# First loads of a one-core transformer block in another order, x and y tiles moved in one transfer where their rows are one run, first statistics ahead of the selection matrix

## The chip, the cores and the metric

The kernel runs on 1 core of one Trainium2 chip. The metric is the device time of one execution in microseconds (us); lower is better. The time of the kernel before is 1021.23 us, the median of 3 runs (1020.6 to 1021.32).

## What is computed

x has 4 batches of 1024 rows with 256 channels. A condition vector per batch sets the scale and shift of each layer norm and the gates. Four stages follow each other, and every weight has a bias:

```
m = silu(mod) @ w_ada + b_ada                       # 9 pieces: shift, scale, gate of three stages
h = _ln(x) * (1 + sc_msa) + sh_msa
x = x + g_msa * self_attn(h)                        # A: windows of 128 rows after a roll by 64, 16 heads
h = _ln(x) * (1 + sc_mca) + sh_mca
x = x + g_mca * topk_cross_attn(h, context)         # B: 77 keys, the best 16 of each row
h = _ln(x) * (1 + sc_mlp) + sh_mlp
x = x + g_mlp * (silu(a) * b @ w_m2 + b_m2)         # C: a, b = halves of h @ w_m1 + b_m1, 1024 wide
out = x + cross_attn(ada_ln(x), ada_ln(context))    # D: second layer, 77 keys, plain softmax
```

The roll by 64 rows makes each window of stage A start 64 rows late: window t of a batch holds rows 64 + 128t to 191 + 128t of that batch, and its last window holds the last 64 rows and the first 64.

## The kernel before

The 4096 rows are cut into 32 tiles of 128 rows, each one window of stage A; 8 tiles make a batch. Each tile goes through the stages A, B, C and D. The stages of different tiles overlap: in round i stage A works on tile i, stage B on tiles i-2 to i-4, stage C on i-4 and i-5, stage D on i-5 to i-7. The order of the work is written out by hand for each engine, in a part `fill()` for the first 8 rounds, a part `body(i)` for the middle and a part `drain()` for the end. Engines and transfers meet through semaphores alone.

What matters for the start:

- SP (SyncE) issues every transfer of the kernel, one behind the other. `load_weights` (L276) loads an array and counts up a semaphore `ld[...]`; `load_x(t)` (L290) loads one x tile as two transfers of 64 rows each into a buffer of two tiles; `store_y(t)` (L295) waits for the finished tile (`yd_ok`) and stores it as two transfers of 64 rows. `write_tables` (L328 to L331) writes the rows of gates and biases to a table in memory, and `read_tables` (L335) reads them back spread over all 128 partitions (`gate`, `gate_b`). `move_input(t)` (L321, L324) turns a normalised tile by way of memory.
- ACT (ScalarE) first waits for `ld["cond"]`, the condition vector `condT` of 4 KB, and computes its silu, `scT`, counting up `silu_done`.
- PE (TensorE) starts with `set_up_modulation(0)` (L1985): 16 small matmuls of `scT` with the first 512 KB of `w_mod`. It waits for `silu_done` and for `ld["mod_a"]`. Then come `transpose_h(0, "A")` (L2053) of the first normalised tile, `project_q` (L2064), `set_up_gates` (L1995, which needs `w_gate`), `project_k` (L2075), `set_up_bias` (L2043), modulation 1 (L1985 again), `scores_a` (L2095) and so on.
- DVE (VectorE) waits for `zeroed` (the memsets of POOL), then builds the selection matrix `sel` from `ident` (`set_up_rows`, L1292, which waits for all three transfers of `ld["small"]`: ident, cols and mask4), then takes the statistics of the first tile (`statistics(0, "A")`, L1368 and L1372, which waits for `x_load`).
- POOL (GpSimd) makes the reciprocal root from the statistics (L494 to L499), and ACT normalises the tile with it (`normalise`, L808). Behind the root of tile 0, POOL's order is `add_bias(0, "A")` (L519), which waits for `table_in[0]`, the two reads of `read_tables(0)`, and only then the root of tile 1. ACT's order is `key_blocks(0)`, `set_up_keys("B")` (L784), `normalise(1, "A")`, `values(0)` and `exponentials_a(0, ...)` (L859), for which the matmuls L2125 wait.

The waits for x and y count transfers: 32 on `x_load` for each tile of a buffer, 32 on `y_out` for each tile stored. In `body(i)` SP stores tile i-9, loads tile i and turns the input of tile i-1.

Of the kernel before, what the change touches and what calls it, by code (L numbers as in the profile page):

```python
# [12 lines left out]
P = 128  # L13
# [3 lines left out]
TPB = LEN // P  # L17
# [47 lines left out]
def block_kernel(nc, a, out):  # L65
    ctx = ExitStack()
    with ctx:
# [172 lines left out]
        def batch(t):  # L240
            return t // TPB
# [17 lines left out]
        def first(t):  # L259
            return t == 0  # L260

        def last(t):
            return t == TILES - 1

# [9 lines left out]
        def _(sp):  # L274
            def load_weights(dst, src, s):
                sp.dma_start(dst, src).then_inc(ld[s], 16)  # L276

            x_blocks = a["x"].rearrange("b (u p) c -> (b u) p c", p=SHIFT)
            out_blocks = out.rearrange("b (u p) c -> (b u) p c", p=SHIFT)
            PER = LEN // SHIFT  # L280

            def halves(t):
                return 2 * t + 1, batch(t) * PER + (2 * t + 2) % PER

            def load_x(t):
                if t >= X_COPIES:
                    sp.wait_ge(xn_ok["A"], t + 1 - X_COPIES)
                    sp.wait_ge(xg_ok["A"], t + 1 - X_COPIES)
                for n, u in enumerate(halves(t)):
                    sp.dma_start(X["A"][n * SHIFT:(n + 1) * SHIFT, t % X_COPIES, :], x_blocks[u]).then_inc(x_load[t % X_COPIES], 16)  # L290

            def store_y(t):
                sp.wait_ge(yd_ok, t + 1)
                for n, u in enumerate(halves(t)):
                    sp.dma_start(out_blocks[u], Y[n * SHIFT:(n + 1) * SHIFT, :]).then_inc(y_out, 16)  # L295

            def set_up_flat(s, part):
                if part == 0:
# [91 lines left out]
            def drain():  # L390
# [8 lines left out]
                store_y(TILES - 2)  # L399
                store_y(TILES - 1)  # L400

            load_weights(condT[:], a["condT"], "cond")
            load_weights(ident[:], a["ident"], "small")
            load_x(0)
            load_weights(w_mod[:, :, 0:4 * P], a["w_mod"][:, :, 0:4 * P], "mod_a")
            load_weights(cols[:], a["cols"], "small")
            load_weights(mask4[:], a["mask4"], "small")
            load_weights(w_qkv[:], a["w_qkv"], "qkv")
# [16 lines left out]
            for i in range(FILL, TILES):  # L425
                body(i)
            drain()
            sp.wait_ge(y_out, 32 * TILES)

        @block.gpsimd  # L430
        def _(pool):
# [68 lines left out]

            def add_bias(t, s):
                if s == "A":
                    pool.wait_ge(x_load[t % X_COPIES], 32 * (t // X_COPIES) + 32)
                else:
                    pool.wait_ge(x_in[s], t + 1)
                if t >= X_COPIES:
                    if s == "C":
                        pool.wait_ge(x_in["D"], t + 1 - X_COPIES)
                    elif s == "D":
                        pool.wait_ge(yd_ok, t + 1 - X_COPIES)  # L510
                    else:
                        pool.wait_ge(x_in[NEXT[s]], t + 1 - X_COPIES)
                if first(t):
                    n = min(LN[s], 2)
                    pool.wait_ge(table_in[n], 48 if n == 2 else 32)
                    if s in "CD":
                        pool.wait_ge(pad_ok["D"], 2)
                bias = bp_row[:] if s == "D" else gate_b[:, LN[s], batch(t), :]
                g.tensor_tensor(XG[s][:, t % X_COPIES, :], X[s][:, t % X_COPIES, :], bias, ALU.add).then_inc(xg_ok[s], 1)  # L519
# [767 lines left out]
        def _(dve):  # L1287
# [74 lines left out]

            def statistics(t, s):
                if s == "A":
                    dve.wait_ge(x_load[t % X_COPIES], 32 * (t // X_COPIES) + 32)
                else:
                    dve.wait_ge(x_in[s], t + 1)
                v.bn_stats(ST[s][:, t % 2, :], X[s][:, t % X_COPIES, :]).then_inc(stats[s], 1)  # L1368
                if not first(t):
                    dve.wait_ge(rstd[s], 4 * t)  # L1370
                dve.wait_ge(stats[s], 2 * t + 1)
                v.bn_aggr(MV[s][:], ST[s][:, t % 2, :]).then_inc(stats[s], 1)  # L1372
# [135 lines left out]
            def residual(t, s):  # L1508
                dve.wait_ge(y_ps[s], t + 1)
                dve.wait_ge(xg_ok[s], t + 1)  # L1510
                y = late_bank(t, f"{s}.Y")[:, 0:CH]
                if s == "D":
                    if not first(t):
                        dve.wait_ge(y_out, 32 * t)
                    v.tensor_tensor(Y[:], y, XG[s][:, t % X_COPIES, :], ALU.add).then_inc(yd_ok, 1)
                    return
                nxt = NEXT[s]
                if t >= X_COPIES:
                    dve.wait_ge(xn_ok[nxt], t + 1 - X_COPIES)
                    dve.wait_ge(xg_ok[nxt], t + 1 - X_COPIES)  # L1520
                if first(t) and s == "B":
                    dve.wait_ge(pad_ok["D"], 2)
                v.tensor_tensor(X[nxt][:, t % X_COPIES, :], y, XG[s][:, t % X_COPIES, :], ALU.add).then_inc(x_in[nxt], 1)
# [14 lines left out]
                v.tensor_tensor(TMP[:], bank("C.dn0")[:, 0:CH], gate_mlp[:, batch(t), :], ALU.mult).then_inc(tmp_ok, 1)  # L1538

            def fill():  # L1540
                statistics(0, "A")
                set_up_modulation(0)
                spread_value_bias()
                set_up_gate()
# [216 lines left out]
            def drain():  # L1761
# [193 lines left out]
                residual(TILES - 2, "D")  # L1955
                residual(TILES - 1, "D")

            dve.wait_ge(zeroed, ZEROED)
            set_up_rows()
            fill()  # L1960
# [633 lines left out]
```

## Time and profile before

| | |
|---|---|
| time, median of 3 runs | 1021.23 us |
| the profiled execution's own time | 1018.24 us |
| its span, from the first to the last instruction | 1016.4 us |
| PE busy | 964.7 us (95%) |
| PE weight loads busy | 848.7 us (84%) |
| DVE busy | 851.5 us (84%) |
| ACT busy | 783.2 us (77%) |
| POOL busy | 682.6 us (67%) |
| mean granted TensorE clock | 0.982 of full |
| x tiles loaded, y tiles stored | 64 transfers of 64 KB each |

The profiled execution took 1018.24 us, which is 2.99 us under the median of the three runs; 1.84 us of it lie outside the span. The page of the profile says how busy each engine was; the views by stage, by time and by wait say where the span is spent. The trunk of the work, from about 240 us to 900 us, is full on PE; the first 140 us and the last 30 us are not.

### The profile page before, as it was taken

How to read it: one execution, taken by the hardware profiler on the slowest of the kernel's cores; microseconds unless marked ns; L12 is line 12 of the kernel's file. 1: busy time of each engine (PE TensorE's matmuls, PEld its weight loads, DVE VectorE, ACT ScalarE, POOL GpSimd, SP SyncE). 2: the span in 40 equal slices, each digit the busy share in tenths (PEclk: the TensorE clock that was granted, in tenths of full speed). 3: DMA queues.
4: the chain of work that ended last, by engine and by line, in shares of the span. 5: the costliest groups of instructions: out<-in, count | busy, mean ns of one | idle time of the engine just before them, and what ended most of it. 6: DMA issues, size and time to landing. Idle time of an engine off the chain costs nothing.

```text
span 1016.4 us, 33157 instructions
## 1 busy us (share of the span) xinstructions
PE 964.7 (95%) x10878; PEld 848.7 (84%) x10878; DVE 851.5 (84%) x4268; ACT 783.2 (77%) x1679; POOL 682.6 (67%) x1090
## 2 busy tenths in 40 slices
PE   6776899999999999999999999999999999999996
PEld 3564688889998888899998888898999888887784
DVE  1477989989999989999999999999999999889643
ACT  1244688888888888888888888888888888887764
POOL 1157356866777777677777777676777777677753
PEclk9777999999999999999999999999999999999999
DMA  8355400000111110000010101000111110000000
GB/s 277 72 92 88 146 17 13 12 19 22 23 23 23 23 23 21 10 22 19 23 23 23 24 22 23 18 12 18 23 23 23 23 23 18 17 7 7 7 7 16
DMA packets 72947, 33.69 MB, mean 33 GB/s; under 512 B 57312, under 2 KB 69753, under 8 KB 72138
## 3 DMA queue, kind: packets, MB, share of 16 engines
q1 hardware_dynamic: 72778, 31.57, 13.2%
q8 instruction: 89, 1.46, 0.6%
q14 instruction: 80, 0.66, 0.2%
HBM read 22.64 MB, written 8.91 MB: 31 GB/s over the span
## 4 chain that ended last, share of the span: by engine, by line
PE 84%; DVE 5%; issue 4%; POOL 4%; ACT 2%; DMA 0%; SPq 0%; DVEq 0%; POOLq 0%; ACTq 0%
PE ps L2188 22%; PE ps L2199 10%; PE ps L2064 8%; PE ps L2177 8%; PE ps L2150 7%; PE ps L2166 7%; PE ps L2136 4%; PE ps L2095 3%; PE ps L2112 3%; PE ps L2075 3%; PE ps L2125 3%; PE ps L2085 2%; PE ps L2053 2%; PE ps L1985 1%; DVE mx_A L1386 1%
## 5 line engine op out<-in xcount | busy, mean ns | idle before, releaser
L2188 PE MATMUL ps<-hT_C,w_m_sb 128*128 128x128 f32 x2048 | 264.4, 278 | 1.3 <-DVE hidden_C L1529 0.8
L2188 PEld LDWEIGHTS ps<-hT_C,w_m_sb 128*128 128x128 f32 x2048 | 247.5, 192 | 13.7 <-issue 7.1
L908 ACT ACTIVATE silu_C<-ps,cols_sb 128x128 f32<-128x128 f32 x256 | 93.6, 368 | 80.4 <-PE ps L2188 76.1
L2199 PE MATMUL ps<-w_m_sb,hidden_C 128*128 128x256 f32 x512 | 121.1, 379 | 0.0
L575 POOL TENSOR_TENSOR p_B<-p_B,rc_B 128x616 f32<-128x616 f32 x64 | 77.8, 1217 | 56.7 <-DVE p_B L1447 56.2
L1439 DVE MATCH_REPLACE8 scores_left_B<-mx_B,scores_left_B 128x77 f32<-128x77 f32 x512 | 107.7, 223 | 0.0
L1435 DVE MATCH_REPLACE8 scores_left_B<-mx_B,scores_B 128x77 f32<-128x77 f32 x512 | 107.2, 223 | 0.0
L2199 PEld LDWEIGHTS ps<-w_m_sb,hidden_C 128*128 128x128 f32 x512 | 92.4, 190 | 9.9
L1386 DVE TENSOR_REDUCE mx_A<-ps 128x8 f32<-128x1024 f32 x64 | 75.5, 1220 | 27.8 <-PE ps L2095 27.8
L1529 DVE SCALAR_TENSOR_TENSOR hidden_C<-ps,cols_sb,silu_C 128x128 f32<-128x128 f32 x256 | 83.4, 337 | 10.6 <-ACT silu_C L908 10.3
L535 POOL TENSOR_TENSOR p_B<-scores_B,mx_B 128x616 f32<-128x616 f32 x64 | 78.5, 1227 | 15.0 <-DVE mx_B L1433 13.7
L575 POOL TENSOR_TENSOR p_D<-scores_D,rc_D 128x616 f32<-128x616 f32 x63 | 77.0, 1225 | 16.3 <-DVE rc_D L1484 9.4
L540 POOL TENSOR_TENSOR scores_D<-scores_D,mx_D 128x616 f32<-128x616 f32 x62 | 76.5, 1234 | 10.2 <-DVE mx_D L1506 10.1
L1437 DVE MAX8 mx_B<-scores_left_B 128x8 f32<-128x77 f32 x512 | 79.1, 222 | 0.1
L1433 DVE MAX8 mx_B<-scores_B 128x8 f32<-128x77 f32 x512 | 75.6, 224 | 1.5 <-ACT scores_B L881 1.4
L859 ACT ACTIVATE pT_A<-ps 128x1024 f32<-128x1024 f32 x64 | 63.5, 1069 | 7.2 <-PE ps L2112 7.1
L1447 DVE SCALAR_TENSOR_TENSOR p_B<-scores_left_B,p_B 128x616 f32<-128x616 f32 x64 | 63.4, 991 | 6.2 <-ACT p_B L887 3.5
L843 ACT ACTIVATE kblk_A<-ps,kb_bias,mask_sb 128x128 f32<-128x128 f32 x128 | 48.1, 457 | 23.4 <-PE ps L2075 18.0
L583 POOL TENSOR_TENSOR x_D<-xg_C,tmp_C 128x256 f32<-128x256 f32 x32 | 24.6, 767 | 51.4 <-DVE tmp_C L1538 51.1
L901 ACT COPY pT_D<-ps 128x512 f32<-128x512 f32 (+1 forms) x96 | 49.3, 519 | 8.5 <-PE ps L2150 6.7
L2150 PE MATMUL ps<-ident_sb,p_B 128*128 128x128 f32 x320 | 50.4, 288 | 2.7 <-POOL p_B L575 2.5
L2150 PE MATMUL ps<-ident_sb,p_D 128*128 128x128 f32 x320 | 50.1, 273 | 0.5 <-POOL p_D L575 0.3
(187 smaller groups left out, 2542.0 us busy)
## 6 DMA issues: line engine op xcount, KB each, us to landing
x_A<-in_x SPq DMA_DIRECT2D x64, 64.0 KB, 2.3
out<-y_D SPq DMA_DIRECT2D x64, 64.0 KB, 2.1
xn_turned<-xn_blocks_A SPq DMA_DIRECT2D x124, 32.0 KB, 2.0
xn_A<-xn_turned SPq DMA_DIRECT2D x31, 128.0 KB, 2.1
w_m_sb<-in_w_m SPq DMA_DIRECT2D x3, 1024.0 KB, 6.2
w_mod_sb<-in_w_mod SPq DMA_DIRECT2D x2, 1024.0 KB, 10.2
gate_b<-row_tables SPq DMA_DIRECT2D x3, 512.0 KB, 5.3
gate<-row_tables SPq DMA_DIRECT2D x2, 512.0 KB, 4.4
```

Source lines behind the costliest of these rows:

```text
L575: g.tensor_tensor(where, src, rc, ALU.mult).then_inc(n_ok[s], 1)
L908: sc.activation(SA[:, j, :], bank(f"C.up{j}")[:, 0:P], ACT.Silu, bias=col("bm1_a", j)).then_inc(sa_ok, 1)
L1386: v.tensor_reduce(MXA[:, :, :, c], wide[:, :, c * 2 * P:(c + 1) * 2 * P].rearrange("p g (j k) -> p g j k", j=2), AX.X, ALU.max).then_inc(m ...
L1435: ins = v.match_replace(R[:, h, :], MXB[:, h, 0:8], S["B"][:, h, :], LOW)
L1437: ins = v.max(MXB[:, h, 8:16], R[:, h, :])
L1439: ins = v.match_replace(R[:, h, :], MXB[:, h, 8:16], R[:, h, :], LOW)
L1529: v.scalar_tensor_tensor(out=G[:, t % G_COPIES, j, :], in0=bank(f"C.up{j}")[:, P:2 * P], scalar=col("bm1_b", j), in1=SA[:, j, :], op0=ALU. ...
L2064: ins = mm(late_bank(t, f"{s}.q")[:, c * P:(c + 1) * P], w[:, k, c * P:(c + 1) * P], HT[s][:, t % HT_COPIES[s], k, :], start=(k == 0), sto ...
L2150: ins = nc.tensor.transpose(late_bank(t, f"{s}.PT{k}")[:, (n - lo) * P:(n - lo + 1) * P], PR[s][:, n * P:(n + 1) * P], ident[:])
L2177: ins = mm(late_bank(t, f"{s}.Y")[:, 0:CH], OT[s][:, k, :], w, start=(k == 0), stop=(k == KC - 1))
L2188: ins = mm(bank(f"C.up{j}")[:, half * P:(half + 1) * P], w_m1[:, k, m:m + P], HT["C"][:, t % HT_COPIES["C"], k, :], start=(k == 0), stop=( ...
L2199: ins = mm(bank("C.dn0")[:, 0:CH], G[:, t % G_COPIES, j, :], w_m2[:, j, :], start=(j == 0), stop=(j == HJ - 1))
```

## The change

SP's first transfers stand in another order: the first part of `w_mod` is first, then `condT`, then x tile 0, then `ident`, `cols` and `mask4`. Before, it was `condT`, `ident`, x tile 0, `w_mod`, `cols`, `mask4`. All that comes behind keeps its order.

A tile of x is loaded, and a tile of y stored, in one transfer of 128 rows where its rows follow each other in memory: for the first 7 tiles of each batch. The last tile of each batch has its two halves at two places and keeps two transfers. The waits count accordingly (`loaded`, `stored`).

On DVE `statistics(0, "A")` stands ahead of the wait for the memsets and of `set_up_rows`.

```diff
+        def parts(t):
+            row = t * P + SHIFT
+            if t % TPB < TPB - 1:
+                return [(0, P, row)]
+            return [(0, SHIFT, row), (SHIFT, P, batch(t) * LEN)]
+        def loaded(t):
+            return 16 * sum(len(parts(u)) for u in range(t % X_COPIES, t + 1, X_COPIES))
+        def stored(t):
+            return 16 * sum(len(parts(u)) for u in range(t + 1))
...
-                for n, u in enumerate(halves(t)):
-                    sp.dma_start(X["A"][n * SHIFT:(n + 1) * SHIFT, t % X_COPIES, :], x_blocks[u]).then_inc(x_load[t % X_COPIES], 16)
+                for lo, hi, row in parts(t):
+                    sp.dma_start(X["A"][lo:hi, t % X_COPIES, :], x_rows[row:row + hi - lo]).then_inc(x_load[t % X_COPIES], 16)
...
-                for n, u in enumerate(halves(t)):
-                    sp.dma_start(out_blocks[u], Y[n * SHIFT:(n + 1) * SHIFT, :]).then_inc(y_out, 16)
+                for lo, hi, row in parts(t):
+                    sp.dma_start(out_rows[row:row + hi - lo], Y[lo:hi, :]).then_inc(y_out, 16)
...
+            load_weights(w_mod[:, :, 0:4 * P], a["w_mod"][:, :, 0:4 * P], "mod_a")
             load_weights(condT[:], a["condT"], "cond")
+            load_x(0)
             load_weights(ident[:], a["ident"], "small")
-            load_x(0)
-            load_weights(w_mod[:, :, 0:4 * P], a["w_mod"][:, :, 0:4 * P], "mod_a")
             load_weights(cols[:], a["cols"], "small")
...
-                    dve.wait_ge(x_load[t % X_COPIES], 32 * (t // X_COPIES) + 32)
+                    dve.wait_ge(x_load[t % X_COPIES], loaded(t))
...
-                        dve.wait_ge(y_out, 32 * t)
+                        dve.wait_ge(y_out, stored(t - 1))
...
             def fill():
-                statistics(0, "A")
                 set_up_modulation(0)
...
+            statistics(0, "A")
             dve.wait_ge(zeroed, ZEROED)
             set_up_rows()
             fill()
```

The order of SP, the queue that issues all transfers, at the start of the program. Before:

```order
L276 DMA condT_sb<-in_condT 128x8
L276 DMA ident_sb<-in_ident 128x128
L290 DMA x_A<-in_x 64x256 x2
L276 DMA w_mod_sb<-in_w_mod 128x2x512
L276 DMA cols_sb<-in_cols 128x54
L276 DMA mask_sb<-in_mask 128x4
L276 DMA w_qkv_sb<-in_w_qkv 128x1536
L290 DMA x_A<-in_x 64x256 x2
L276 DMA w_gate_sb<-in_w_gate 128x1536
```

And with the change (its lines are numbered some 11 to 15 higher):

```order
L291 DMA w_mod_sb<-in_w_mod 128x2x512
L291 DMA condT_sb<-in_condT 128x8
L301 DMA x_A<-in_x 128x256
L291 DMA ident_sb<-in_ident 128x128
L291 DMA cols_sb<-in_cols 128x54
L291 DMA mask_sb<-in_mask 128x4
L291 DMA w_qkv_sb<-in_w_qkv 128x1536
L301 DMA x_A<-in_x 128x256
L291 DMA w_gate_sb<-in_w_gate 128x1536
```

`w_mod` moved from behind four transfers to the front, `condT` from first to second, and each x tile became one issue.

The order of DVE at the start. Before:

```order
L1292 TENSOR_REDUCE sel<-ident_sb 128x32
L1368 BN_STATS st_A<-x_A 128x6
L1372 BN_AGGR mv_A<-st_A 128x2
L1324 SCALAR_TENSOR_TENSOR scaleT<-ps,cols_sb 128x8
L1324 SCALAR_TENSOR_TENSOR shiftT<-ps,cols_sb 128x8
```

And with the change:

```order
L1379 BN_STATS st_A<-x_A 128x6
L1383 BN_AGGR mv_A<-st_A 128x2
L1303 TENSOR_REDUCE sel<-ident_sb 128x32
L1335 SCALAR_TENSOR_TENSOR scaleT<-ps,cols_sb 128x8
L1335 SCALAR_TENSOR_TENSOR shiftT<-ps,cols_sb 128x8
```

The two instructions of the statistics moved ahead of the one that builds `sel`; nothing else on DVE moved.

The order of SP in the middle of the program, where tiles are stored and loaded. With the change:

```order
L306 DMA out<-y_D 64x256 x2
L301 DMA x_A<-in_x 128x256
L332 DMA xn_turned<-xn_blocks_A 64x4x32 x4
L335 DMA xn_A<-xn_turned 128x256
L306 DMA out<-y_D 128x256
L301 DMA x_A<-in_x 128x256
```

Before, each `out<-y_D` and each `x_A<-in_x` there read `64x256 x2`; the first row here is the last tile of a batch, which keeps its two transfers. PE, ACT and POOL have the same order in both kernels.

## Rows read from the trace of the kernel before

**Rows 1.** Busy time by stage: length, PE, PEld, DVE, ACT, POOL, PEclk, DMA, GB/s

```profile
8.00:30.00 22.00, 19.45 (x86) 12.24 (x87) 6.04 (x21) 3.54 (x9) 1.23 (x5) 0.88 0.87 290
...
240.00:900.00 660.00, 659.91 (x7744) 593.64 (x7744) 600.13 (x3065) 559.34 (x1204) 480.71 (x762) 1.00 0.09 20
```

**Rows 2.** The chain in order of time, first 60 us: start, us, what

```profile
2.90 4.12 DMA w_mod_sb<-in_w_mod
...
7.16 3.54 PE ps L1985 x16
10.70 0.54 PE ps L2053 x2
...
14.20 4.47 PE ps L1995 x8
...
47.73 1.95 PE ps L1985 x16
```

**Rows 3.** DMA issues of the first 18 us: KB, us from issue to landing

```profile
condT_sb<-in_condT SPq DMA_DIRECT2D x1, 4.0 KB, 1.7
w_mod_sb<-in_w_mod SPq DMA_DIRECT2D x1, 512.0 KB, 4.1
cols_sb<-in_cols SPq DMA_DIRECT2D x1, 27.0 KB, 3.5
w_gate_sb<-in_w_gate SPq DMA_DIRECT2D x1, 768.0 KB, 6.9
w_qd_sb<-in_Wq SPq DMA_DIRECT2D x1, 256.0 KB, 14.3
```

**Rows 4.** Timeline of SP's queue: start, us, engine, line, transfer

```profile
0.74 0.39 SPq L276 DMA_DIRECT2D condT_sb<-in_condT  x1
...
1.65 1.21 SPq L290 DMA_DIRECT2D x_A<-in_x  x2
2.90 0.60 SPq L276 DMA_DIRECT2D w_mod_sb<-in_w_mod  x1
3.55 0.60 SPq L276 DMA_DIRECT2D cols_sb<-in_cols  x1
...
6.31 0.58 SPq L276 DMA_DIRECT2D w_gate_sb<-in_w_gate  x1
...
12.63 0.43 SPq L276 DMA_DIRECT2D w_qd_sb<-in_Wq  x1
```

**Rows 5.** Timeline, 0 to 11 us, ACT and DVE; the wait ahead in brackets

```profile
2.41 0.21 ACT L1280 ACTIVATE scT<-condT_sb 128x8 f32<-128x8 f32 x1 [0.40 <-DMA condT_sb<-in_condT]
...
7.53 0.37 DVE L1292 TENSOR_REDUCE sel<-ident_sb 128x32 f32<-128x128 f32 x1 [7.53 <-DMA mask_sb<-in_mask]
7.82 0.42 DVE L1368 BATCH_NORM_STATS2 st_A<-x_A 128x6 f32<-128x256 f32 x1
...
9.88 0.60 ACT L808 ACTIVATE xn_A<-x_A,neg_mean_A,rstd_A 128x256 f32<-128x256 f32 x1 [7.25 <-POOL neg_mean_A L499]
```

**Rows 6.** Timeline, 25 to 35 us: the table's way to POOL and ACT

```profile
25.05 0.26 SPq L331 DMA_DIRECT2D row_tables<-bias_rows  x1
...
27.36 0.35 SPq L335 DMA_DIRECT2D gate<-row_tables  x1
...
32.88 0.73 POOL L519 TENSOR_TENSOR xg_A<-x_A,gate_b 128x256 f32<-128x256 f32 x1 [22.89 <-DMA gate_b<-row_tables]
...
33.93 0.93 ACT L784 ACTIVATE kT_B<-ps,cols_sb 128x308 f32<-128x308 f32 x2 [12.15 <-PE ps L2009]
...
34.60 0.19 POOL L499 TENSOR_TENSOR neg_mean_A<-ve_A,rstd_A 128x1 f32<-128x1 f32 x1
```

**Rows 7.** Busy time by stage, columns as in rows 1, around the clock's first fall

```profile
25.00:31.00 6.00, 5.58 (x28) 3.91 (x27) 2.68 (x6) 0.00 (x0) 0.00 (x0) 0.50 0.48 132
...
31.50:38.00 6.50, 3.59 (x41) 2.59 (x41) 3.41 (x5) 4.04 (x7) 2.44 (x6) 1.00 0.10 31
```

**Rows 8.** Timeline, the last finished tile of y

```profile
1012.93 0.42 DVE L1515 TENSOR_TENSOR y_D<-ps,xg_D 128x256 f32<-128x256 f32 x1 [4.26 <-PE ps L2177]
```

More of the change, by code:

```diff
@@ L276, in load_weights @@
                 sp.dma_start(dst, src).then_inc(ld[s], 16)
[L278 to L283, printed above, removed]
+            x_rows = a["x"].rearrange("b l c -> (b l) c")
+            out_rows = out.rearrange("b l c -> (b l) c")
             def load_x(t):
@@ L427, in _ @@
             drain()
-            sp.wait_ge(y_out, 32 * TILES)
+            sp.wait_ge(y_out, stored(TILES - 1))
         @block.gpsimd
@@ L502, in add_bias @@
                 if s == "A":
-                    pool.wait_ge(x_load[t % X_COPIES], 32 * (t // X_COPIES) + 32)
+                    pool.wait_ge(x_load[t % X_COPIES], loaded(t))
                 else:
```

## The prediction

> **What bounds the kernel now.** I read the busy time by stage first. From 240 to 900 us PE is busy for 659.91 of 660 us at the full granted clock [rows 1]. Nothing that spares SP an issue can shorten that part, unless PE waited for it, and it does not. So the change can pay only where PE is not full: at the start and at the end.
>
> At the start I read the chain of waits in order of time. It begins with SP issuing four transfers (condT, ident, two halves of x), then w_mod, which is issued at 2.90 us and lands 4.12 us later, at 7.02. PE's first matmuls, L1985, start at 7.16 and take 3.54 us; the transposes L2053 follow at 10.70, the gates L1995 at 14.20 [rows 2]. The reader is to see that PE is released by the landing of w_mod, while silu had long been done (2.41 + 0.21 = 2.62 us) [rows 5]. From there the chain stays on PE, with short steps on DVE and ACT, up to about 34.9 us. There a second chain meets it. SP writes the last row of the table at 25.05, can read it back from 27.36, and POOL waits for `gate_b` until 32.88, then makes the root of tile 1, done at 34.60 + 0.19 = 34.79. ACT finishes kT_B at 33.93 + 0.93 = 34.86 and goes on with the normalising that needs this root [rows 6]. The two chains arrive 0.07 us apart. So whatever the start gains is kept only as far as both move.
>
> **The change, part by part.**
>
> *w_mod first.* It is issued at SP's first slot, 0.74 us [rows 4], instead of 2.90: 2.16 us earlier. Nothing stands ahead of it. With its own 4.12 us it lands at 4.86.
>
> *condT second.* It is issued one w_mod issue later, at 0.74 + 0.60 + 0.05 = 1.39. Alone it landed in 1.7 us [rows 3], which would be 3.1. But it now stands behind 512 KB. The nearest row is cols, a small transfer that stood directly behind w_mod: issued at 3.55, landed 3.5 us later, at 7.05, so 0.03 us behind w_mod [rows 3, 4]. The mask, one further small transfer behind, ended DVE's wait at 7.53, 0.5 behind w_mod [rows 5]. So condT lands between 3.1 (it passes w_mod) and 5.4 (0.5 behind); I take 4.95, by cols. Silu takes 0.21 and its hand-over some 0.1, so PE starts at 5.25. The bounds of PE's start are 5.00 (w_mod alone, with the 0.14 that PE took before) and 5.7. The gain at PE's start is 7.16 - 5.25 = 1.9 us, between 1.5 and 2.16.
>
> The Trainium skill ("DMA: Bandwidth & Descriptors", section "Queues, rings and completion order") says that a transfer's count lands only after every earlier write of the same DMA engine. By that rule condT cannot pass w_mod and the start is 5.25; by the row of condT alone it would be 5.00. The rule speaks against this order by 0.25 us, and the row of cols agrees with it.
>
> *x tile 0 and the statistics.* x is issued third, at 1.39 + 0.39 + 0.05 = 1.83. One issue of 128 rows replaces two that took 1.21 together [rows 4]; I take 0.6 for it, the bounds are 0.6 and 1.2. Its 128 KB go behind w_mod; at the 290 GB/s of 8 to 30 us [rows 1] they need 0.45 us, so x lands at about 5.5 with the delay of landing. From the start of the statistics to the end of the normalising it took 9.88 + 0.60 - 7.82 = 2.66 us [rows 5]. With the statistics first on DVE, that gives a normalised tile at 8.2. PE's matmuls L1985 end at 5.25 + 3.54 = 8.79, so the transposes do not wait. Before, the tile was ready at 10.48 and PE at 10.70, 0.2 us apart. Had `sel` kept its place, the statistics would have waited for the mask (about 6.0 to 6.5) and for 0.3 us of `sel`, and the tile would be ready at 9.0 to 9.5, up to 0.7 us after PE. So the move on DVE is worth nothing by itself and guards 0.2 to 0.7 us of the gain. `sel` itself is first used near 19.6 us and has cover.
>
> *The transfers behind.* All bytes are the same. Before, w_mod and the mask were through by 7.0 to 7.4. Now w_mod is through at 4.86, and 225 KB (condT, x, ident, cols, mask) take 0.8 us more at 290 GB/s: 5.7. So the stream behind moves by about 1.3 us. It cannot move less than 0.6, the one x issue saved ahead of it, nor more than the 2.16 of w_mod. w_gate landed at 6.31 + 6.9 = 13.2 and was needed at 14.20 [rows 2 to 4]; now 11.9 against 12.3. The margin shrinks from 1.0 to 0.4 us and holds; at the bound of 0.6 it would cost 0.3.
>
> *The table chain.* DVE's last bias row moves with PE, 1.9 us, so SP issues the last table row at 23.15. Its landing took until 27.36, which is 2.3 us: 25.45. But w_qd, the last weight, landed at 12.63 + 14.3 = 26.93 [rows 3, 4] and now lands at 25.6; the row stands behind it. So the reads go out at about 25.7 instead of 27.36, and POOL's root is ready at 34.79 - 1.65 = 33.15. ACT's kT_B ends at 34.86 - 1.9 = 32.96. The later of the two decides: 1.65 us earlier than before. The bounds are 0.6 + 0.6 = 1.2 (the two x issues ahead of w_qd) and 1.9. I take 1.6.
>
> *Later.* Behind 35 us the chain runs over engines, without a transfer at a fixed time, so 1.6 us are handed through to the trunk. The merged x and y transfers save SP some 0.6 us a tile, beside waits of SP that are longer. At the end, DVE waited 4.26 us ahead of the last y for PE's L2177, not for the store of the tile before [rows 8]; and the last tile keeps two transfers. Both are worth 0, in cover of PE's trunk and of that wait; without the cover the store would give 0.6 us. The bounds are 0 and 0.6.
>
> **The sum.** 1.6 us against the profiled execution: 1018.24 to 1016.6, its span 1016.4 to 1014.8. The median of the runs is 2.99 us above the profiled execution; I take the same difference from it: 1021.23 - 1.6 = 1019.6 us, -0.16%. A measurement of this kernel can tell about 0.2% from no change, 2.04 us. The forecast lies just inside.
>
> **The rivals.**
>
> *More than the sum: the clock.* The granted clock was 0.50, which is 1.2 GHz, from 25 to 31 us with PE busy for 5.58 of 6 us; then it was full [rows 7]. How much PE work meets the low level is not fixed by the program's order. The same 16 matmuls L1985 took 3.54 us at the start and 1.95 at 47.73 [rows 2]. If the earlier start lets half of that low stretch fall away, 5.58 / 2 / 2 = 1.4 us come on top: 3.0 us, 1018.2 us. A full move of the table chain (1.9 to 2.16) would also carry the time past 0.2%. For it: the gaps of PE ahead of 25 us are unchanged in length but come earlier. Against it: nothing says that they come at a better moment. Chance 0.36.
>
> *Hidden: the table does not move.* If the weights ahead of the table drain no earlier, POOL's root stays at 34.79 and all is given back at ACT: 1021.2 us. Against it: SP saves two issues ahead of w_qd for certain. Chance 0.08.
>
> *Slower: a further low stretch of the clock.* PE was busy for only 3.59 us of 31.5 to 38 [rows 7], so it has gaps at full clock too. If the shifted gaps add low stretches, each costs up to 5.58 / 2 = 2.8 us where PE is the chain. One leaves 1.2 us of loss (1022.4), two give 1021.23 - 1.6 + 5.6 = 1025.2. It decides from 3.6 us, since 1.6 must be made up and 2.04 passed. Against it: three runs lie within 0.72 us. Chance 0.06.
>
> The Trainium skill ("TensorE: Matmul & The Clock Gate", section "What's actually happening") says that the monitor of PE's activity runs on freely and does not begin anew with a kernel. By that rule a shift of 1.9 us may cost or give as said in the two clock rivals; no row here shows which.
>
> **How the numbers follow.** The forecast has 0.50, the clock's gift 0.36, hidden 0.08, slower 0.06. Faster by over 0.2% is 0.36; within 0.2% is 0.50 + 0.08 = 0.58; slower 0.06. The forecast's own range by its bounds (1.2 to 2.0) is 1019.2 to 1020.0. The range to 8 in 10 takes in most of the gift and the hidden case: 1018.0 to 1021.8.
>
> **What would show it.** In the trace after: L1985 starts at 5.0 to 5.7; the wait ahead of it is for condT's silu, not for w_mod; L2053 follows it without a gap; POOL's first L519 starts at about 31.2 instead of 32.88; ACT's table load behind it is 1.6 us earlier; the trunk has the same length. Wrong would be a first matmul later than 5.7, a wait of L1995 for w_gate, POOL's wait ending above 32, a low-clock stretch of another length in the first 140 us, or a trunk that changes.

## The result, and the profile after

The kernel with the change took 1017.05 us (median of 13 runs, 1014.68 to 1019.49). The kernel before, run beside it on the same chip, took 1019.97 us (13 runs, 1017.77 to 1022.96). The ratio is 0.9975, 95% interval 0.9966 to 0.9985: faster by 1.5 to 3.5 us. A second measurement of the same kernel (`e11_after_again`) gave 0.9966 (0.9952 to 0.9981). The forecast was 1019.6 us with a gain of 1.6, and the time lies below its range. Two executions at about 1936 us, one of the kernel before and one of `e10_order_late`, are in a slower state and in none of the figures here.

The two profiled executions are only 0.47 us apart (1018.24 and 1017.77 us; spans 1016.4 and 1015.8), so the profile is read for where things moved, and the runs for how much it paid.

The chain of waits in order of time, 0 to 16 us of the kernel after (start, us, what):

```profile
0.74 0.71 SPq L291
...
1.51 3.57 DMA condT_sb<-in_condT
...
5.36 3.58 PE ps L1996 x16
8.94 0.54 PE ps L2064 x2
...
10.37 2.08 PE ps L2075 x8
12.44 3.93 PE ps L2006 x5
```

The chain now begins with w_mod's issue and goes on with condT. PE starts at 5.36 instead of 7.16 [rows 2]: 1.80 us earlier. The transposes follow without a gap. The gates are 14.20 - 12.44 = 1.76 us earlier, and do not wait for w_gate.

The timeline of the same stretch:

```profile
0.74 0.71 SPq L291 DMA_DIRECT2D w_mod_sb<-in_w_mod  x1
...
1.51 0.57 SPq L291 DMA_DIRECT2D condT_sb<-in_condT  x1
2.12 0.43 SPq L301 DMA_DIRECT2D x_A<-in_x  x1
...
4.97 0.43 SPq L291 DMA_DIRECT2D w_gate_sb<-in_w_gate  x1
5.10 0.21 ACT L1291 ACTIVATE scT<-condT_sb 128x8 f32<-128x8 f32 x1 [3.09 <-DMA condT_sb<-in_condT]
5.34 0.43 DVE L1379 BATCH_NORM_STATS2 st_A<-x_A 128x6 f32<-128x256 f32 x1 [5.34 <-DMA x_A<-in_x]
...
6.91 0.37 DVE L1303 TENSOR_REDUCE sel<-ident_sb 128x32 f32<-128x128 f32 x1 [0.92 <-DMA mask_sb<-in_mask]
...
7.41 0.60 ACT L819 ACTIVATE xn_A<-x_A,neg_mean_A,rstd_A 128x256 f32<-128x256 f32 x1 [2.10 <-POOL neg_mean_A L510]
...
10.67 0.44 SPq L291 DMA_DIRECT2D w_qd_sb<-in_Wq  x1
```

condT landed at 1.51 + 3.57 = 5.08, though alone it had needed 1.7 us [rows 3]. The tile was normalised at 8.01, 0.8 us ahead of the transposes; `sel` waited for the mask until 6.91, and no wait of the chain above is for `sel`. One x issue of 128 rows took 0.43 us; two of 64 had taken 1.21 [rows 4].

The DMA issues of that stretch (KB, us from issue to landing):

```profile
w_gate_sb<-in_w_gate SPq DMA_DIRECT2D x1, 768.0 KB, 6.1
w_mod_sb<-in_w_mod SPq DMA_DIRECT2D x1, 512.0 KB, 4.1
...
w_qd_sb<-in_Wq SPq DMA_DIRECT2D x1, 256.0 KB, 13.8
...
condT_sb<-in_condT SPq DMA_DIRECT2D x1, 4.0 KB, 3.6
```

w_gate landed at 4.97 + 6.1 = 11.1, 1.3 us ahead of the gates. w_qd landed at 10.67 + 13.8 = 24.5, where before it was 26.9: 2.5 us earlier.

The timeline of the table chain, 23 to 35 us:

```profile
23.41 0.25 SPq L342 DMA_DIRECT2D row_tables<-bias_rows  x1
...
24.79 0.34 SPq L346 DMA_DIRECT2D gate<-row_tables  x1
...
30.32 0.73 POOL L530 TENSOR_TENSOR xg_A<-x_A,gate_b 128x256 f32<-128x256 f32 x1 [22.79 <-DMA gate_b<-row_tables]
...
33.89 0.93 ACT L795 ACTIVATE kT_B<-ps,cols_sb 128x308 f32<-128x308 f32 x2 [13.77 <-PE ps L2020]
```

The read went out at 24.79 instead of 27.36 and POOL started at 30.32 instead of 32.88 [rows 6], both 2.57 us earlier. Yet ACT's kT_B starts at 33.89, where it started before (33.93): it waits for PE. Its table load behind comes only 0.12 us earlier. The busy time by stage says why (length, PE, PEld, DVE, ACT, POOL, PEclk, DMA, GB/s):

```profile
23.00:33.00 10.00, 9.02 (x36) 6.33 (x36) 3.17 (x7) 0.00 (x0) 2.44 (x6) 0.50 0.36 112
...
8.00:30.00 22.00, 18.89 (x80) 10.92 (x80) 7.06 (x20) 2.95 (x9) 0.00 (x0) 0.84 0.85 298
240.00:900.00 660.00, 659.91 (x7744) 593.65 (x7743) 600.16 (x3067) 559.38 (x1204) 481.22 (x763) 1.00 0.09 20
```

The granted clock was 0.50, the 1.2 GHz level, through the whole of 23 to 33 us. In the profile before the low level ended near 31.5 [rows 7]. In this execution the clock ate most of the gain just there: the same instructions of the other engines run 1.76 us earlier at 8 to 33 us, 0.04 at kT_B, then 1.3 at 45 to 75 us, 2.2 near 95 us, and 0.7 from 110 us to the end. The trunk is the same in both, 659.91 us of 660. Later low stretches in the first 140 us take time away or give it back, in either kernel, and in these two executions they leave 0.7 of the 1.8 us.

### The profile page after: what moved, and what is told of

Same layout as the page of the kernel before. It is cut to its first block, busy times and chain, and to the rows that moved or that the text cites. A ratio compares the mean times of both kernels' runs of the same rounds, so it can differ in the third digit from the quotient of the medians.

```text
span 1015.8 us, 33101 instructions
## 1 busy us (share of the span) xinstructions
PE 965.6 (95%) x10878; PEld 849.4 (84%) x10878; DVE 852.1 (84%) x4268; ACT 783.1 (77%) x1679; POOL 682.7 (67%) x1090
## 4 chain that ended last, share of the span: by engine, by line
PE 85%; issue 4%; DVE 4%; POOL 4%; ACT 2%; DMA 0%; DVEq 0%; SPq 0%; POOLq 0%; ACTq 0%
PE ps L2199 22%; PE ps L2210 10%; PE ps L2075 8%; PE ps L2188 8%; PE ps L2161 7%; PE ps L2177 7%; PE ps L2147 4%; PE ps L2106 3%; PE ps L2123 3%; PE ps L2136 3%; PE ps L2086 3%; PE ps L2096 2%; PE ps L2064 2%; PE ps L1996 1%; DVE mx_A L1397 1%
## 5 line engine op out<-in xcount | busy, mean ns | idle before, releaser
L594 POOL TENSOR_TENSOR x_D<-xg_C,tmp_C 128x256 f32<-128x256 f32 x32 | 24.5, 765 | 51.3 <-DVE tmp_C L1549 51.1
```

## The experiments

Each kernel was timed beside the kernel before on the same chip. Three explanations were on trial: P, the start of PE's chain carries the gain; T, the table chain by way of POOL does; M, the later merged transfers do. In the first expectations P is called S. The table sums up all; start and gates are PE's first modulation matmul and its first gate matmul (useless matmuls apart), table is SP's read of the table, all in us, by the timeline of one profiled execution each (its gates are some 0.07 us ahead of the chain's). Most kernels have 12 runs, `e6_after_root1` and `e16_warm_again` 6 and `e7_warm` 7.

| kernel | start | gates | table | ratio (95% interval) |
|---|---|---|---|---|
| before | 7.16 | 14.13 | 27.36 | 1 |
| after | 5.36 | 12.37 | 24.79 | 0.9975 (0.9966 to 0.9985) |
| e11_after_again | 5.45 | 12.46 | 24.78 | 0.9966 (0.9952 to 0.9981) |
| e1_order | 5.47 | 13.19 | 26.55 | 0.9993 (0.998 to 1.0005) |
| e18_order_again | 5.27 | 13.87 | 26.78 | 0.9982 (0.9966 to 0.9997) |
| e10_order_late | 5.55 | 13.02 | 24.59 | 0.9991 (0.9977 to 1.0005) |
| e2_merge | 6.43 | 13.41 | 26.84 | 0.999 (0.9976 to 1.0003) |
| e19_merge_again | 6.65 | 13.62 | 26.65 | 0.9976 (0.9964 to 0.9988) |
| e13_first_two | 5.39 | 12.39 | 24.47 | 0.9971 (0.9957 to 0.9986) |
| e3_sel_first | 5.44 | 12.66 | 24.68 | 0.9978 (0.9962 to 0.9994) |
| e4_cond_first | 5.47 | 13.51 | 26.88 | 0.9965 (0.9949 to 0.998) |
| e17_cond_again | 5.53 | 12.51 | 24.67 | 0.9974 (0.9963 to 0.9985) |
| e5_before_root1 | 7.05 | 14.03 | 27.43 | 0.9995 (0.9981 to 1.0008) |
| e6_after_root1 | 5.36 | 12.37 | 24.91 | 0.9962 (0.9947 to 0.9977) |
| e12_root1_late | 5.34 | 12.35 | 24.14 | 0.9969 (0.9954 to 0.9984) |
| e14_silu7 | 6.79 | 13.80 | 25.85 | 0.9987 (0.9974 to 1.0) |
| e15_silu13 | 8.33 | 15.33 | 27.79 | 0.9997 (0.9983 to 1.0011) |
| e9_before_warm | 7.14 | 14.12 | 27.87 | 0.9972 (0.9962 to 0.9981) |
| e7_warm | 5.44 | 11.95 | 24.77 | 0.9959 (0.9944 to 0.9973) |
| e16_warm_again | 5.31 | 12.30 | 24.15 | 0.9946 (0.9926 to 0.9966) |

### The parts alone

`e1_order` is the kernel before with the new order of SP's first transfers and with the statistics first on DVE; it has no `parts`, and tiles still move in halves. Against the kernel after:

```diff
-                for lo, hi, row in parts(t):
-                    sp.dma_start(X["A"][lo:hi, t % X_COPIES, :], x_rows[row:row + hi - lo]).then_inc(x_load[t % X_COPIES], 16)
+                for n, u in enumerate(halves(t)):
+                    sp.dma_start(X["A"][n * SHIFT:(n + 1) * SHIFT, t % X_COPIES, :], x_blocks[u]).then_inc(x_load[t % X_COPIES], 16)
...
```

> The new order of the first loads and the statistics ahead of the selection matrix, with x and y still moved in halves. If the start alone carries the gain (theory S), the time is 0.16 to 0.25% under the kernel before (about 1.6 to 2.5 us), the first matmuls start near 5.4 us as with the whole change, and POOL's first bias addition near 31.5 (one x issue more ahead of the last weights). If the merged transfers carry a share (theory M), this kernel keeps clearly less, under 1 us.

`e2_merge` is the kernel before with merged tiles, in the old order of loads and statistics:

```diff
-                for n, u in enumerate(halves(t)):
...
+                for lo, hi, row in parts(t):
...
```

> Only the merged transfers of x and y; first loads and statistics in the old order. Theory S: within 0.1% of the kernel before; the first matmuls start near 6.6 us (one x issue of 0.5 to 0.6 us saved ahead of w_mod), so 0.5 us faster at most. Theory M: about 1 us or more faster, with a trunk from 240 to 900 us that holds the same work in less time.

In `e1_order` PE starts early, but then waits for w_gate: SP issued it at 6.54, with two halves each of tiles 0 and 1 ahead of it, and it landed 6.6 us later. The timeline of `e1_order`:

```profile
10.47 2.08 PE L2064 MATMUL ps<-hT_A,w_qkv_sb 128*128 128x128 f32 x8 [0.90 <-ACT hT_A L820]
...
13.19 4.11 PE L1995 MATMUL ps<-w_gate_sb,scT 128*4 128x512 f32 x8 [0.64 <-issue]
```

In the kernel after, w_gate is issued at 4.97 and this wait is gone. Both kernels seemed to gain little, so both were repeated:

> The kernel before with the order of the first transfers and the statistics moved, x and y in halves (the same kernel as e1_order). Theory P (the start of PE's chain carries the gain): PE's matmuls start at 5.5 us, the gates at 13.1, so 1.0 to 1.3 us faster than before, ratio 0.9987 to 0.9990. Rival (the order alone carries what the whole change carries, and e1 was low by chance): ratio 0.9970 to 0.9978. Rival (the order alone gives nothing): 0.9997 to 1.0003.

> The kernel before with its tiles of x and y merged and the old order (the same kernel as e2_merge). Theory P: PE starts at 6.43 us, 0.73 earlier than before, so 0.7 us faster, ratio 0.9993, as for e2_merge (0.9990). Rival (the merges carry 1 us or more besides the start): ratio 0.9980 to 0.9985. Rival (nothing): 1.0000.

The repeat of the order waited 1.47 us ahead of the gates in its profile; the repeat of the merge gained 2.4 us. With two measurements each, the order alone stands at 0.9988 (1.3 us), the merge alone at 0.9983 (1.7 us). Together that is 3.0 us, and the whole change, measured twice, gives 0.9970, 3.0 us. So the parts add, as far as 1 us can be told; the first pair, which had suggested that one needs the other, was low by as much as its intervals allow. The merge alone is more than P expects: its PE starts only 0.5 to 0.7 us earlier, and it gains 1.7.

`e13_first_two` merges only x tiles 0 and 1; the later x tiles and all of y move in halves:

```diff
             if t % TPB < TPB - 1:
-                return [(0, P, row)]
+                return [(0, SHIFT, row), (SHIFT, P, row + SHIFT)]
...
+        def x_parts(t):
+            return [(0, P, t * P + SHIFT)] if t < X_COPIES else parts(t)
...
-                for lo, hi, row in parts(t):
+                for lo, hi, row in x_parts(t):
```

> The changed kernel, but only x tiles 0 and 1 are loaded in one transfer; all later x tiles and all y tiles go in halves as before. Theories S and T: the same as the whole change, 0.2 to 0.3% faster than before, since only the two issues ahead of the weights matter. Theory M (later transfers matter): about 1 us less of a gain.

> The changed kernel once more, unaltered, for its time and for how much its profile differs from one execution to the next. Theory T: 0.2 to 0.3% faster than the kernel before; the read of the table issued near 24.8 us; only the stretches of low clock lie elsewhere.

`e11_after_again` is the kernel after, timed once more. `e13_first_two` gives all that the whole change gives beside it (0.9971 and 0.9966), within the 1.5 us of either interval. M falls: the merges pay through the two issues that stand ahead of the weights, and nowhere else that can be measured.

`e3_sel_first` puts the statistics back behind `sel`; `e4_cond_first` issues condT ahead of w_mod, all else as in the change (`e17_cond_again` is its repeat):

```diff
# e3
             def fill():
+                statistics(0, "A")
...
-            statistics(0, "A")
             dve.wait_ge(zeroed, ZEROED)
             set_up_rows()
# e4
-            load_weights(w_mod[:, :, 0:4 * P], a["w_mod"][:, :, 0:4 * P], "mod_a")
             load_weights(condT[:], a["condT"], "cond")
+            load_weights(w_mod[:, :, 0:4 * P], a["w_mod"][:, :, 0:4 * P], "mod_a")
```

> The whole change, but the selection matrix ahead of the first statistics as before. My prediction gave this move 0.2 to 0.7 us: the statistics start near 7.2 us behind sel (mask landed at 6.9), the normalised tile is ready near 9.9, and the transposes start 0.9 to 1.0 us later than 8.94. If the loss is handed through, the time is 0.1% over the changed kernel; if the second chain or the clock covers it, there is no difference.

> The whole change, but condT ahead of w_mod. condT lands near 2.4 us as before and silu is done by 2.7; w_mod is issued near 1.2 and lands near 5.3, so the first matmuls start near 5.45, within 0.1 us of the changed kernel's 5.36. The time is the same within 0.1%. If instead condT behind w_mod costs what the wait for silu shows, the matmuls start clearly earlier, near 5.0.

> The changed kernel with condT ahead of w_mod once more. The same time as the changed kernel, 0.2 to 0.35% faster than before. If its first profile was an untypical execution, w_qkv now lands near 9 us and PE's gates start near 12.5 us instead of 13.51.

With `sel` first, the tile is normalised at 8.42 + 0.60 = 9.02 instead of 8.01, and the gates are 0.3 us later; the time shows no difference. With condT first, PE waits for w_mod and starts at 5.47 and 5.53: silu's 0.2 us goes, one issue ahead of w_mod comes. The two orders are worth the same within 1.5 us. One profile of condT first had the weights landing late (gates 13.51, table 26.88), its repeat had not (12.51, 24.67), in the same program: landings vary by a microsecond or two between executions.

### The table chain

`e5_before_root1` and `e6_after_root1` take the root of tile 1 out of the table's shadow, by POOL's order alone. `e10_order_late` is `e1_order` with w_q and w_qd issued behind the table's reads, so that nothing stands ahead of the rows; `e12_root1_late` does both to the kernel after.

```diff
# e5, e6, e12: POOL's order
+                reciprocal_root(1, "A")
                 add_bias(0, "A")
-                reciprocal_root(1, "A")
# e10, e12: SP, behind the reads of the table (and taken out ahead of fill())
+                load_weights(w_q[:], a["w_q"], "b")
+                load_weights(w_qd[:], a["Wq"], "d")
```

> The kernel before, with one edit: on POOL the reciprocal root of tile 1 stands ahead of the first bias addition, so it no longer waits for gate_b. Theory T (where the clock is high at 25 to 32 us, the table chain sets the end of the first stage; where it is low, PE's matmuls do): the normalising of tile 1 starts at once behind kT_B, 2 to 3 us earlier than 34.8 in a high-clock execution and not earlier in a low-clock one, so the time falls by 0.5 to 2 us (0.05 to 0.2%). Theory P (PE's chain alone sets the start): no change.

> The changed kernel with the same edit on POOL. Theory T: both ends of the first stage now hang on PE alone, so the difference to the same edit on the kernel before is the gain of PE's start, 1.8 us (0.18%), and against the kernel before it is 0.3 to 0.4% faster. Theory P: the same 0.25% as the changed kernel.

> Only the new order of the first loads with the statistics first (x and y in halves, which alone gave 0.16 to 0.7 us), and w_q and w_qd issued behind the reads of the table instead of ahead of its rows. Theory T (the table's last row stands behind the weights that are still on their way, and its way to POOL sets the end of the first stage in many executions): the read of the table is issued 1.3 to 1.4 us behind its last row, near 25.1 us instead of 26.55, and the time is 1.5 to 2.5 us under the kernel before, as with the whole change. If the queue's tail is not the cause, it stays where the order alone was, within 1 us of the kernel before.

> The changed kernel with the root of tile 1 first on POOL and with w_q and w_qd behind the reads of the table. With the root first, POOL no longer hands the table's lateness on, so the late weights should add nothing: 0.35 to 0.45% faster than the kernel before, as with the root alone. If it is clearly faster still, the table was also waited for elsewhere, by DVE's output weights.

The timeline of `e5_before_root1` shows the root done at 28.7 instead of 34.8, and ACT still late:

```profile
28.49 0.19 POOL L499 TENSOR_TENSOR neg_mean_A<-ve_A,rstd_A 128x1 f32<-128x1 f32 x1
...
32.98 1.40 POOL L519 TENSOR_TENSOR xg_A<-x_A,gate_b 128x256 f32<-128x256 f32 x2 [4.30 <-DMA gate_b<-row_tables]
...
35.65 0.93 ACT L784 ACTIVATE kT_B<-ps,cols_sb 128x308 f32<-128x308 f32 x2 [13.78 <-PE ps L2009]
```

The time did not move (0.9995, with 0.9981 still inside its interval). `e10_order_late` moved the table by 2.8 us and got 0.9991, no more than the order alone.

But T does not fall altogether. In six of the profiled executions ACT stands still behind kT_B until POOL has the root: `e2_merge` 2.10 us, `e4_cond_first` 2.02, `e17_cond_again` 1.05, `e14_silu7` 0.67, `e3_sel_first` 0.55, `e19_merge_again` 0.28. The timeline of `e4_cond_first`:

```profile
31.38 0.93 ACT L795 ACTIVATE kT_B<-ps,cols_sb 128x308 f32<-128x308 f32 x2 [10.37 <-PE ps L2020]
...
34.10 0.19 POOL L510 TENSOR_TENSOR neg_mean_A<-ve_A,rstd_A 128x1 f32<-128x1 f32 x1
...
34.33 0.60 ACT L819 ACTIVATE xn_A<-x_A,neg_mean_A,rstd_A 128x256 f32<-128x256 f32 x1 [2.02 <-POOL neg_mean_A L510]
...
38.54 1.94 PE L2136 MATMUL ps<-pT_A,v_A 128*32 128x128 f32 x32 [4.91 <-issue]
```

PE had stood idle for 2.78 us ahead of these matmuls in the kernel after; here it is 4.91. So the table chain is last in some executions: those in which PE is at kT_B early (30.3 to 32.7 us) while the root comes at 31.9 to 34.3. With the root first (e6, e12) this wait cannot come; they stand at 0.9962 and 0.9969 against 0.9970, at most 1 us better on their middles, which their intervals do not resolve. And e5 alone could not test the prediction's claim that the two chains arrive together, since there PE's start had not moved. What the runs show is that the table chain does not carry most of the gain.

### PE's start by itself

`e14_silu7` and `e15_silu13` are the kernel after with silu computed 7 and 13 times in sequence. The transfers, the merges and the order of every engine stay; PE alone starts later. The edit is e14's; e15 has 12 in place of 6.

```diff
+            for n in range(6):
+                sc.activation(scT[:], condT[:], ACT.Silu).then_inc(extra, 1)
+                act.wait_ge(extra, n + 1)
```

> The changed kernel with the silu of the condition computed seven times, each waiting for the one ahead, so that PE's first matmuls start about 1.6 to 2.2 us later than 5.4, near where they started before, while the transfers land as in the changed kernel. Theory P (PE's start carries the gain): the time is that of the kernel before within 0.08%. If the transfers' earlier landing has a share, 0.1% or more of the gain is kept.

> The same with thirteen silus: PE's start 3.3 to 4.2 us later than in the changed kernel. Theory P with a slope of one: 1.6 to 2.2 us slower than with seven, 0.15 to 0.2% slower than the kernel before. A slope above one (1.3 to 1.6 us of time for each us of start) would come from stretches of low clock.

PE's timeline in `e15_silu13`:

```profile
8.33 3.58 PE L2000 MATMUL ps<-scT,w_mod_sb 128*128 128x4 f32 x16 [8.33 <-ACT scT L1295]
...
15.33 4.77 PE L2010 MATMUL ps<-w_gate_sb,scT 128*4 128x512 f32 x8
```

From the whole change (0.9970) a start 1.4 us later costs 1.7 us (0.9987), one 2.9 us later costs 2.7 us (0.9997). By the outer two, PE's start is worth about 0.9 us for each us, with 0.6 of doubt either way, since each ratio is known to some 1.4 us. PE's start thus carries a share of the gain. P as it was put before the runs fails. With thirteen silus the kernel was to be 0.15 to 0.2% slower than before; it is 0.03% faster, at most 0.11% slower by its interval, though PE starts 1.17 us later. With seven it was to be within 0.08% of the kernel before; 0.13% of the gain is left, which its interval does not tell from 0.08. On the line of 0.9 a kernel that starts at 7.16 would still be some 1.4 us faster than before, give or take 1.

### The clock

`e7_warm` adds useless matmuls of constants ahead of the first modulation, of the second, and of the first weighting of values, and the root of tile 1 as in e6; their results are used nowhere. `e9_before_warm` adds the same to the kernel before, and `e16_warm_again` repeats `e7_warm`.

```diff
+            g.memset(EV[:], 1.0).then_inc(warm_ok, 1)
...
+            ones = EV[:].rearrange("p n r -> p (n r)")
+
+            def warm(n, widths):
+                for w in widths:
+                    mm(ps[:, n, 0:w], ones[:, 0:P], ones[:, 0:w], start=True, stop=True)
...
+                if first(t):
+                    warm(4, (512, 512))
...
+                pe.wait_ge(warm_ok, 1)
+                warm(7, (512, 512, 128))
...
+                warm(4, (512,))
```

> The changed kernel with the root of tile 1 first, and with matmuls of no use on constant data where PE waits: from about 1.3 to 5.2 us, ahead of modulation 1 (one of 512 columns) and ahead of the first values of stage A (two). The output is the reference's. If the clock's low level in the first 45 us costs what the rows show (16 matmuls L1985 in 3.5 against 1.95 us, L2024 in 5.3 against 3.6), it is 3 to 5 us faster than the kernel before on top of the change, 0.5 to 0.8% in all, and its runs spread less than the 1.5 us (standard deviation) of the others. If the clock does not matter there, the same as the changed kernel with the root first.

> The same two additions (root of tile 1 first, matmuls of no use where PE waits) on the kernel before, whose first loads are in the old order. Against the same additions on the changed kernel it shows what the change gives where the clock is held: by PE's start 1.8 us, by the table chain (which here hides behind nothing on POOL) no more. Theory M (merged transfers count in the trunk) would leave a larger difference, and a trunk of another length.

> The kernel with the root of tile 1 first and the matmuls of no use in PE's waits once more, since it had few runs: 0.35 to 0.5% faster than the kernel before if the first result holds, 0.1% or more ahead of the changed kernel.

PE's timeline in `e7_warm`, then in its repeat, the same program:

```profile
1.31 3.69 PE L1988 MATMUL ps<-ev_A 128*128 128x512 f32 x6 [1.31 <-POOL ev_A L452]
5.44 1.95 PE L2004 MATMUL ps<-scT,w_mod_sb 128*128 128x4 f32 x16 [0.44 <-ACT scT L1293]
8.12 0.69 PE L2072 MATMUL ps<-ident_sb,xn_A 128*128 128x128 f32 x2 [0.73 <-ACT xn_A L821]
```

```profile
1.31 4.21 PE L1988 MATMUL ps<-ev_A 128*128 128x512 f32 x6 [1.31 <-POOL ev_A L452]
5.31 3.56 PE L2004 MATMUL ps<-scT,w_mod_sb 128*128 128x4 f32 x16
8.73 0.67 PE L2072 MATMUL ps<-ident_sb,xn_A 128*128 128x128 f32 x2
```

In the first the modulation takes 1.95 us, in the second 3.56, though both had PE busy from 1.31 us on. The repeat still has the lowest time of all, 1014.44 us (6 runs): its time does not hang on the first group alone. Against before, ACT's exponentials run 2.4 and 2.8 us earlier near 37 us in the two profiles, 3.2 and 3.9 near 66 us, and 3.2 and 4.0 to the end of the trunk; nothing is given back.

How much of that the useless matmuls give is shown on the kernel before alone: with them and the root first it is at 0.9972 (`e9_before_warm`), with the root first and without them at 0.9995 (`e5_before_root1`), timed beside each other: 2.3 us. On the kernel after, the root alone gives 0.9962 (`e6_after_root1`) and both together 0.9959 and 0.9946. The forecast for them was 0.5 to 0.8%; the versions at 0.9959 and 0.9946 are 4 to 5.5 us faster than the kernel before, but that the matmuls add to the root is not shown there. Beside each other, the kernel after with both (`e7_warm`) is 1.3 us faster than the kernel before with both, where 1.8 was expected.

The runs themselves say what goes with the clock. Each has a mean granted clock over its span. Of 144 runs of the kernel before, beside the experiments, the 52 with 0.983 or more took 1018.38 us on average, the 73 between 1020.09, and the 19 with 0.978 or less 1022.63. Of 37 runs of the whole change (with `e11_after_again` and `e13_first_two`) the 22 with 0.983 or more took 1016.30 and the 15 between 1017.98; none had 0.978 or less. At equal clock the change gains 2.1 us in either class; over all runs 2.8 (1019.81 to 1016.98). The 0.7 us between is the better mix of clocks. These classes mix chips. On the one chip that timed both e11 and e13 it is 1.8 us in either class (35 runs before, 24 after) and 3.3 in all, so the mix has 1.5 there.

Part of the mix is one stretch near the end. In six of the 20 profiles (`e1_order`, `e3_sel_first`, `e10_order_late`, `e11_after_again`, `e12_root1_late`, `e18_order_again`) the granted clock over 910 to 1012 us is 0.97 and 2.1 to 2.4 us are lost there against the profile before; in the other 14 it is 0.99 or 1.00 and at most 0.3 us is lost. All six have a mean granted clock of 0.977 to 0.979; of the others only `e7_warm` is so low. `e11_after_again` has the stretch and the kernel after has not, in the same program. Whether the change makes it rarer is not shown. In the first 120 us, too, one program differs from itself: the exponentials near 144 us come 0.75 us ahead of before's in the kernel after and 1.42 in its repeat, 0.82 ahead and 2.06 behind in the two profiles of the order, 0.29 and 2.13 ahead in those of the merge.

## Why the prediction was wrong

Its mechanism held at PE's start. Two terms of the sum did not: the 1.6 us that were "handed through to the trunk" were 2.8 to 3.0 in the runs, and the level that they were taken from lay 1.3 us too high. Together that is the miss of 2.55 us: 1019.97 was measured for the kernel before where 1021.23 stood, and 2.92 for the gain where 1.6 stood.

1. **PE's start.** Forecast 5.25, gain 1.9; measured 5.36, gain 1.80. condT did land behind w_mod: 5.08 against 0.74 + 4.1 = 4.84, so 0.24 behind, between the 0.03 of cols and the 0.5 of the mask. The Trainium skill ("DMA: Bandwidth & Descriptors", section "Queues, rings and completion order") has a count land only after earlier writes of the same DMA engine; by that rule condT's count could not come ahead of the writes of w_mod on the engines that both use, and the 3.6 us agree with it.
2. **Statistics.** Worth nothing by themselves: `e3_sel_first` has the same time. They guard 0.3 us at the gates (12.66 against 12.37), near the low end of what was given.
3. **"So the stream behind moves by about 1.3 us": mis-sized.** It measured 2.1 to 2.5 (w_gate landed at 11.1 instead of 13.2, w_qd at 24.5 instead of 26.9). The sum had taken 0.6 us for an x issue from two that took 1.21; the issue of 128 rows took 0.43, and the weights' issues behind it 0.43 instead of 0.6. The margin at w_gate, said to shrink to 0.4, grew to 1.3.
4. **"The later of the two decides ... I take 1.6": the bound was mis-sized.** The table moved by 2.57, not 1.65, and POOL's first L519 came at 30.32, not 31.2, so it no longer cut PE's 1.8. That is worth 0.2 us and does not make the gain. The reading itself was right for one execution only. In the profile after, PE was last at kT_B by far, at the low clock; in six others the root was last. ACT's table load, foretold 1.6 us earlier, came 0.12 earlier, with a low stretch of another length, which the prediction had named as a sign of being wrong.
5. **"1.6 us are handed through to the trunk": this step failed.** In the profiled pair 0.7 us reached the trunk, in the runs 2.8 to 3.0 us were gained. PE's 1.8 us, at some 0.9 us for each us (e14, e15), account for 1.6. The part that was missing is some 1.2 to 1.4 us. The clock's mix accounts for 0.7, or 1.5 on one chip, by the classes above; this is argued from the runs, not shown by an experiment. Whether there is a rest beside it stays open. The part stays in e14 and e15, whose PE starts late, and shows in the merge alone (e2, e19), not in the later merges (e13) nor in the table's reads (e10). That the earlier landing of the weights makes late landings rarer, as in the profile of `e4_cond_first`, would fit; no run here tells.
6. **Later merges and the end, 0.** Right: e13, and DVE's last wait was 4.26 us before [rows 8] and 4.25 after.
7. **The level.** "I take the same difference from it": the median of three runs, 1021.23, was taken as the kernel's time. The 13 runs beside the kernel after, these three among them, have 1019.97, and 144 runs beside the experiments average 1019.81. The three agreed within 0.72 us by chance, and lay 1.3 to 1.4 us high. Even the right gain would have given 1018.3 from there. The error in the gain and this one are of the same size.
8. **The rival "the clock's gift"** (3.0 us, chance 0.36) has the right total, for a reason only partly right. In the profile no low stretch fell away: 23 to 33 us were low, longer than before. The gift, as far as there is one, is in the distribution over runs: 0.7 to 1.5 us where 1.4 was named. That the total agrees is in part luck. The Trainium skill ("TensorE: Matmul & The Clock Gate", section "What's actually happening") has the monitor of activity run on freely and not begin with a kernel; the two profiles of the same program in e7 and e16, 1.95 and 3.56 us for the same matmuls, agree with it.

The range had been made from the bounds of the sum around 1021.23. The spread of the runs of one kernel, 1017.8 to 1023 us, was not in it.

## What to carry to other kernels

Order the first transfers by what the first matmul needs last, and count every small issue ahead of the large weights: w_qd landed at 26.9 before, at 12.45 + 13.5 = 25.95 with the order alone, and at 24.5 with two issues saved besides. Which of two near chains is last can change from one execution to the next: look at several profiles, and free one chain where the other has moved. Where runs of one kernel spread by 5 us, three of them are no level; take the forecast as a ratio, and repeat an experiment before building on a difference of 1 us.

## What the runs showed of the hardware

- How long an issue took on SP differed with what stood ahead of it: w_gate's took 0.43 us in the kernel after and 0.58 in the kernel before [rows 4] and in `e1_order`, where two halves of x stand directly ahead.
- The small rows of the table could be read back 1.32 us after their last write with w_qd issued behind the reads (in `e12_root1_late`, 22.82 to 24.14), and 1.38 in the kernel after. Where w_qd had 1.9 us or more still to go when they were written it took longer: 2.31 before (25.05 to 27.36 [rows 6]), 2.90 in `e6_after_root1` (22.01 to 24.91).
- In `e16_warm_again` the granted clock stands at 1.00 from 1 to 8 us, but PE's 16 matmuls of the first modulation took 3.56 us; the same 16 took 1.95 at 47.73 us in the kernel before [rows 2], where the granted clock of 45 to 60 us is 1.00. The rows of busy time by stage of `e16_warm_again`:

```profile
1.00:8.00 7.00, 6.69 (x19) 4.55 (x19) 0.98 (x3) 1.82 (x3) 3.50 (x16) 1.00 0.78 219
```

- The low level also comes in the drain in some executions. At 913 us `e1_order` is 0.81 us ahead of the kernel before, and it ends 1.32 us behind it (1019.56 and 1018.24). Its rows, and then those of the kernel after, for the same stretches, show 0.85 us more of PE in the last of them, for about as many matmuls:

```profile
935.00:945.00 10.00, 8.64 (x89) 7.76 (x89) 7.21 (x49) 5.70 (x12) 8.98 (x8) 0.83 0.07 15
1000.00:1012.00 12.00, 9.16 (x110) 7.11 (x114) 7.31 (x13) 5.12 (x11) 4.87 (x4) 0.86 0.11 23
```

```profile
935.00:945.00 10.00, 8.64 (x101) 7.73 (x102) 8.56 (x59) 6.62 (x15) 9.01 (x8) 1.00 0.05 15
1000.00:1012.00 12.00, 8.31 (x112) 6.06 (x112) 6.16 (x10) 5.50 (x12) 4.84 (x4) 1.00 0.04 12
```
